# Rotary attention of a hybrid layer: eight groups as a straight program, and the first group's row maxima inside the projection

### Which function is being tuned?

```python
# x: (1, 1024, 512), 32 heads of 16, everything in float32
def attention_fwd(x, wq, wk, wv, wo, n_heads=32):
    xq, xk, xv = [(x @ w.T).reshape(B, T, n_heads, hd) for w in (wq, wk, wv)]
    xq, xk = rotary_pos_emb(xq), rotary_pos_emb(xk)
    scores = jnp.einsum('bqhd,bkhd->bhqk', xq, xk) * hd ** (-0.5)
    scores = jnp.where(causal[None, None], scores, NEG_INF)
    probs = jax.nn.softmax(scores.astype(jnp.float32), axis=-1)
    out = jnp.einsum('bhqk,bkhd->bqhd', probs, xv).reshape(B, T, C)
    return out @ wo.T

x = x + attention_a(_layernorm(x), wq, wk, wv, wo)
x = x + ffn(_layernorm(x), ...)
x = x + attention_b(_layernorm(x), ...)      # ALiBi, 32 query heads on 8 key heads of 128
x = x + ffn(_layernorm(x), ...)
```

### What does the change do?

The attention block becomes one straight program over the eight groups; the two spare groups in `parts`, their copies, loads and pieces are gone. A new class, `FirstMaxima`, takes the pieces of group 0 in the projection block: after each store of two token tiles, SyncE loads these tiles' columns of groups 0 and 1, and behind its own last transpose TensorE takes the pieces of group 0 in the order of query tiles. The maxima are split, transposed and written into the stack there too. The attention block starts with the first 18 pieces of group 1. For the room, the raw weights lie where the rows of groups 0 and 1 come later, `prod` and `rot` lie in the attention's output tile, the output weights lie in `xt_h`, and the layer norm of this stage has two PSUM banks and two buffers where it had three.

```diff
+A_BUFS = 4
+A_PARTS = 3
+A_ROWS = 6 * DA
+A_UNITS = GA * NT
+A_LINKS = 5
+A_TERMS = ((0, 0), (0, 1), (0, 2), (1, 0), (1, 1), (2, 0))
+A_PIECES = [(hh, i, c, span) for hh in range(GA) for i in range(NT) for c, span in enumerate(key_spans(i))]
+A_FIRST = sorted(A_PIECES, key=lambda piece: piece[1])
...
+    BANKS = (0, 1, 2, 3, 4, 5)
...
+        rows = sb("first_rows", [P, 4, GA * T], BF16)
+        self.rows = rows
+        self.q_st = [rows[:, 2 * b, :].rearrange("p (h t) -> p h t", h=GA) for b in range(2)]
+        self.k_st = [rows[:, 2 * b + 1, :].rearrange("p (h t) -> p h t", h=GA) for b in range(2)]
...
+    def raw_weights(self):
+        flat = self.rows[:, :, :].rearrange("p b n -> p (b n)").bitcast(F32)
+        return [flat[:, k * 3 * C:(k + 1) * 3 * C] for k in range(KC)]
+    def load_rows(self, queue, b, h, sides=(0, 1)):
+        cols = slice(2 * h * P, 2 * (h + 1) * P)
+        rows = [self.parts_dram[a].rearrange("(n g h d) t -> n g d h t", n=2, g=NGA, h=GA) for a in range(A_PARTS)]
+        for s, (qa, ka) in enumerate(A_TERMS):
+            at = slice(s * DA, (s + 1) * DA)
+            for dst, n, a in ((self.q_st[b], 0, qa), (self.k_st[b], 1, ka)):
+                if n in sides:
+                    queue.dma_start(dst[at, :, cols], rows[a][n, b][:, :, cols]
+                                    ).then_inc(self.loaded[1] if b else self.rows_in[h], 16)
+    def store_max(self, sp):
+        sp.wait_ge(self.credited["max_out"], 1 + 1)
+        for a in range(A_PARTS):
+            sp.dma_start(self.q_st[0][A_ROWS + a:A_ROWS + a + 1, :, :],
+                         self.max_rows[a * A_UNITS:(a + 1) * A_UNITS, :]).then_inc(self.max_in[0], 16)
...
+    def score_pieces(self, pe):
+        pe.wait_ge(self.made, 2)
+        for n, (hh, i, c, (k0, k1)) in enumerate(A_FIRST):
+            if hh == 0 and c == 0 and i % 2 == 0:
+                pe.wait_ge(self.rows_in[i // 2], 16 * 2 * len(A_TERMS))
+            if n >= len(self.BANKS):
+                pe.wait_ge(self.credited["piece_max"], 1 + n + 1 - len(self.BANKS))
+            out = self.ps[:, self.BANKS[n % len(self.BANKS)], 0:k1 - k0]
+            last_span = k1 == P * (i + 1)
+            last = pe.matmul(out, self.q_st[0][0:A_ROWS, hh, i * P:(i + 1) * P], self.k_st[0][0:A_ROWS, hh, k0:k1],
+                             start=True, stop=not last_span)
+            if last_span:
+                last = pe.matmul(out[:, k1 - k0 - P:k1 - k0], self.const["ident_bf"][:, :], self.mask[:, :],
+                                 start=False, stop=True)
+            last.then_inc(self.credited["piece_scored"], 1)
...
+    def max_of_pieces(self, dve):
+        for n, (hh, i, c, (k0, k1)) in enumerate(A_FIRST):
+            u = hh * NT + i
+            dve.wait_ge(self.credited["piece_scored"], 1 + n + 1)
+            dve.tensor_reduce(self.part_max[:, c, u:u + 1], self.ps[:, self.BANKS[n % len(self.BANKS)], 0:k1 - k0],
+                              AX.X, ALU.max).then_inc(self.credited["piece_max"], 1)
...
-        prod = sb("prod", [P, 2, 4, C // 2])
-        rot = sb("rot", [P, 2, 2 * C])
+        prod = o_all[:, 0:NT // 2, :].rearrange("p (b r) (a c) -> p b (r a) c", b=2, a=2)
+        rot = o_all[:, NT // 2:NT, :].rearrange("p (b r) c -> p b (r c)", b=2)
...
-            for b in range(2):
-                sp.wait_ge(stored[b], 16 * 6 * (NT // 4))
+                sp.wait_ge(stored[h % 2], 16 * 6 * (h // 2 + 1))
+                if h == 0:
+                    sp.wait_ge(weights.w_low, KC)
+                sides = (0, 1) if h + 1 < NT // 2 else (0,)
+                first.load_rows(sp, 0, h, sides)
+                first.load_rows(sp, 1, h, sides)
+            first.store_max(sp)
+            sp.wait_ge(first.max_in[0], 16 * A_PARTS)
+            sp.wait_ge(first.loaded[1], 16 * 2 * len(A_TERMS) * (NT // 2))
...
+            pe.wait_ge(rot_done, NT)
+            pe.wait_ge(v_done, NT)
+            first.score_pieces(pe)
+            first.turn_max(pe)
...
+            act.wait_ge(stored[1], 16 * 6 * (NT // 4))
+            first.load_rows(act, 0, NT // 2 - 1, (1,))
+            first.load_rows(act, 1, NT // 2 - 1, (1,))
...
+            first.max_of_pieces(dve)
+            first.split_max(dve)
+            first.take_max(dve)
...
-            load(0, 0, slice(0, GA // 2), half_loaded)
-            load(0, 0, slice(GA // 2, GA))
-            load(1, 1)
             load_wo(0)
             load_wo(1)
-            for a in range(A_PARTS):
-                rows = parts_dram[a].rearrange("(n r) t -> n r t", n=2)
-                sp.dma_start(rows[:, C:C + 2 * GA * DA, :], rows[:, 0:2 * GA * DA, :]).then_inc(copied, 16)
-            sp.wait_ge(max_out, 1 + 1)
-            store_max(0)
-            sp.wait_ge(copied, 16 * A_PARTS)
-            with sp.Fori(0, NGA // A_BODY) as it:
-                for g in range(A_BODY):
-                    sp.wait_ge(scored, count(S, it, max(0, g - 1), 0))
-                    load((g + 2) % A_BODY, A_BODY * it + g + 2)
-                    sp.wait_ge(max_out, count(1, it, g + 1, 1))
-                    store_max((g + 1) % A_BODY)
-            for b in range(A_BODY):
-                sp.wait_ge(loaded[b], 16 * 12 * (3 if b < 2 else 2))
-            sp.wait_ge(max_in[0], 16 * A_PARTS * 3)
+            for g in range(NGA - 1):
+                if g + 2 < NGA:
+                    sp.wait_ge(scored, count(S, max(0, g - 1), 0))
+                    load((g + 2) % A_BUFS, g + 2)
+                sp.wait_ge(max_out, count(1, g + 1, 1))
+                store_max((g + 1) % A_BUFS)
...
-                    pool.wait_ge(mixed, count(SETS, it, max(0, g - 1), 0))
-                    pool.tensor_tensor(gate_pool[:, g % 2:g % 2 + 1], const["neg_half"][:, 0:1],
-                                       const["neg_half"][:, 0:1], ALU.add)
-                    pool.tensor_copy(v4[g % 2][:, :, :, 0:DA],
-                                     v_all[:, :, bass.ds((A_BODY * it + g) * (GA * DA), GA * DA)]
-                                     .rearrange("p t (h d) -> p t h d", h=GA)).then_inc(v4_ready, 1)
+            for g in range(NGA):
+                if g >= 2:
+                    pool.wait_ge(mixed, count(SETS, g - 1, 0))
+                pool.tensor_copy(v4[g % 2][:, :, :, 0:DA],
+                                 v_all[:, :, g * (GA * DA):(g + 1) * (GA * DA)]
+                                 .rearrange("p t (h d) -> p t h d", h=GA)).then_inc(v4_ready, 1)
+                if g < 2:
+                    pool.wait_ge(v4_ready, count(1, g, 1))
+                    pool.memset(k_st[2 + g][A_ROWS:ROWS, :, :], 1.0).then_inc(ones_made, 1)
+                    pool.wait_ge(ones_made, 3 + g)
...
-            pe.wait_ge(made, 2)
-            pe.wait_ge(v4_zeroed, 4)
-            for n in range(NP):
-                piece(0, 0, n, FIRST_BANKS)
-            turn_max(0, 0)
             for n in range(pieces_before(SHIFT)):
-                piece(0, 1, n, PIECE_BANKS)
-            pe.wait_ge(ones_made, A_BODY)
-            with pe.Fori(0, NGA // A_BODY) as it:
-                for tau in range(A_BODY * S + 3):
-                    g, t = tau // S, tau % S
-                    if g < A_BODY:
-                        score(it, tau)
-                    for gg in range(A_BODY):
-                        for k in range(SETS):
-                            n = tau - (S * gg + A_SET_END[k] + 2)
-                            if 0 <= n < len(blocks_a(k)):
-                                mix(it, gg, k, n)
-                    if g < A_BODY:
-                        g, t = (tau + SHIFT) // S, (tau + SHIFT) % S
-                        for n in range(pieces_before(t), pieces_before(t + 1)):
-                            piece(it, g + 1, n)
-                        if t == MAX_AT:
-                            turn_max(it, g + 1)
-                    for gg, half in jobs_at(tau, 1):
-                        turn_rows(it, gg, half)
+                piece(1, n)
+            for tau in range(NGA * S + 3):
+                g, t = tau // S, tau % S
+                if g < NGA:
+                    score(tau)
+                for gg in range(NGA):
+                    for k in range(SETS):
+                        n = tau - (S * gg + A_SET_END[k] + 2)
+                        if 0 <= n < len(blocks_a(k)):
+                            mix(gg, k, n)
+                g, t = (tau + SHIFT) // S, (tau + SHIFT) % S
+                if g + 1 < NGA:
+                    for n in range(pieces_before(t), pieces_before(t + 1)):
+                        piece(g + 1, n)
+                    if t == MAX_AT:
+                        turn_max(g + 1)
+                for gg, half in jobs_at(tau, 1):
+                    turn_rows(gg, half)
...
-        parts_dram = [nc.dram_tensor(f"parts{a}", [2 * (C + 2 * GA * DA), T], BF16, kind="Internal").ap() for a in range(3)]
+        parts_dram = [nc.dram_tensor(f"parts{a}", [2 * C, T], BF16, kind="Internal").ap() for a in range(3)]
...
```

(169 more changed lines are left out.)

146 lines of the change are left out of this document (73 added, 73 removed).

### What did one profiled run look like?

How to read it: one execution, slowest core, us unless ns; L and a number is a source line. 1 busy time by engine, 2 the same in 40 slices (tenths; PEclk the granted TensorE clock), 3 DMA queues, 4 the chain that set the end, 5 groups by cost and what they waited for, 6 DMA issues and landing times. The chain is left out here.

```text
span 1736.0 us, 27172 instructions
## 1 busy us (share of the span) xinstructions
PE 1560.1 (90%) x9208; PEld 1201.3 (69%) x9208; DVE 1161.5 (67%) x2897; ACT 826.5 (48%) x2097; POOL 365.9 (21%) x310
## 2 busy tenths in 40 slices
PE   3975599799979589999999999999999999999969
PEld 2752244344468478888888888888888888888757
DVE  5446477577756457767767867767767767767855
ACT  2550355456521245555555555555554655555521
POOL 3003000001020223133132232232232232322120
PEclk9985799899989689999999999999999999999979
DMA  3136354332310110010010010010010000000011
GB/s 138 37 93 117 58 63 50 39 38 38 51 44 0 61 37 19 7 37 13 13 37 13 13 37 7 19 37 7 19 37 5 22 26 13 25 1 1 1 43 49
DMA packets 39191, 59.41 MB, mean 34 GB/s; under 512 B 5878, under 2 KB 18422, under 8 KB 39030
## 3 DMA queue, kind: packets, MB, share of 16 engines
q1 hardware_dynamic: 39054, 57.65, 14.8%
HBM read 49.03 MB, written 9.96 MB: 34 GB/s over the span
## 5 line engine op out<-in xcount | busy, mean ns | idle before, releaser
L1278 ACT ACTIVATE ab_prob<-ab_prob,ab_neg_max 128x128 f32<-128x128 f32 (+7 forms) x256 | 201.6, 788 | 245.4 <-DVE ab_neg_max L1348 244.2
L687 DVE TENSOR_REDUCE ra_part_max<-ps 128x1 f32<-128x512 f32 (+1 forms) x450 | 219.6, 548 | 92.9 <-PE ps L580 54.2
L1365 DVE TENSOR_TENSOR ab_pt_l<-ps,ab_pt_h 128x512 fp32r<-128x512 f32 x288 | 197.7, 687 | 71.3 <-ACT ab_pt_h L1306 70.4
L1348 DVE CUSTOM_DVE_ANT_0 ab_prob<-ps,rel 128x512 f32<-128x512 f32 (+3 forms) x256 | 150.3, 587 | 112.9 <-PE ps L52 112.4
L1306 ACT CAST ab_pt_h<-ps 128x512 fp32r<-128x512 f32 x288 | 171.6, 598 | 108.7 <-PE ps L1225 108.3
L675 ACT ACTIVATE ra_pt<-ps 128x1024 f32<-128x1024 f32 x128 | 130.1, 1023 | 176.1 <-PE ps L607 133.7
L50 PE MATMUL ps<-b_w_h,b_xt_h 128*128 128x512 f32 (+1 forms) x512 | 188.9, 369 | 16.3 <-DVE ab_v_l L1385 13.7
L1225 PE MATMUL ps<-ident,ab_prob 128*128 128x128 f32 x1152 | 173.5, 273 | 2.5 <-DVE ab_qt_l L1357 1.2
L52 PE MATMUL ps<-b_w_h,b_xt_l 128*128 128x512 f32 (+1 forms) x512 | 175.6, 343 | 0.0
L51 PE MATMUL ps<-b_w_l,b_xt_h 128*128 128x512 f32 (+1 forms) x512 | 175.2, 342 | 0.0
L1373 DVE TENSOR_SCALAR ab_prob<-ab_prob,ab_recip 128x128 f32<-128x128 f32 (+7 forms) x256 | 166.0, 649 | 9.1
(11 more groups left out here) (185 smaller groups left out, 3513.9 us busy)
## 6 DMA issues: line engine op xcount, KB each, us to landing
ab_raw<-in_wqkv SPq DMA_DIRECT2D x28, 384.0 KB, 3.6
ab_raw<-in_wbo SPq DMA_DIRECT2D x32, 256.0 KB, 2.6
ra_q_st<-parts SPq DMA_DIRECT2D x54, 128.0 KB, 6.3
ra_k_st<-parts SPq DMA_DIRECT2D x54, 128.0 KB, 6.9
parts<-pa_stage SPq DMA_DIRECT2D x24, 256.0 KB, 3.3
a_raw<-in_wa SPq DMA_DIRECT2D x4, 768.0 KB, 10.0
f_raw<-in_wf SPq DMA_DIRECT2D x8, 324.0 KB, 4.0
x<-in_x SPq DMA_DIRECT2D x8, 256.0 KB, 5.6
```

The costliest lines, as they stand in the source:

```text
L687: dve.tensor_reduce(part_max[:, c, u:u + 1], ps[:, banks[n % len(banks)], 0:k1 - k0], AX.X, ALU.max).then_inc(piece_max, 1)
L1278: act.activation(prob[:, t % 2, h, 0:w], prob[:, t % 2, h, 0:w], ACT.Exp, bias=neg_max[:, t % 2, h, pieces_per_head(t % NT) - 1:pieces_per ...
L1348: dve.tensor_tensor_reduce(out=prob[:, t % 2, h, k0:k1], in0=ps[:, n % 2, a:b], in1=const["rel"][:, SLIDE - i * P + k0:SLIDE - i * P + k1] ...
L1365: dve.tensor_tensor(pt_l[:, n % PT, :], ring_bank("p", u, j), pt_h[:, n % PT, :].bitcast(F32), ALU.subtract).then_inc(emptied, 1)
```

### What were the times without the change?

| | before |
|---|---|
| time, median of 3 | 1734.89 us (1734.73 to 1735.58) |
| profiled execution | 1737.81 us, span 1736.0 us |
| PE busy | 1560.1 us (90%) |
| DVE busy | 1161.5 us (67%) |
| ACT busy | 826.5 us (48%) |
| POOL busy | 365.9 us (21%) |
| granted TensorE clock, mean | 0.955 |

### Did it help?

The kernel now needs 2.6% less time.

| | before | after |
|---|---|---|
| time, median | 1735.24 us (1734.73 to 1736.56) | 1690.01 us (1689.20 to 1692.34) |
| ratio, 95% interval | 1 | 0.974 (0.9724 to 0.9757) |
| span of the profiled execution | 1736.0 us | 1687.1 us |
| PE busy | 1560.1 us | 1540.0 us |
| granted TensorE clock, mean | 0.955 | 0.969 |

45 us faster; between the two profiled spans lie 48.9 us, as the profiled execution before was one of the longer ones (1737.8 us) and the one after one of the shorter (1689.3 us). The forecast was 1689 us, between 1676 and 1704.

The account below looks back on a forecast made before the run. Bound by latency in front of the rotary attention and by TensorE inside it. Front -26, seam -14, tail -8 and layer-norm cost +2 sum to -46 us: 1689 us, between 1676 and 1704.

Parts of the forecast that it names:

- Front: Before the rotary attention: group 0's rows loaded and first maxima taken during the projection bring the first score 26 us earlier.
- the cost of the projection: In the projection stage: the layer norm has two banks where it had three, costing 2 us.
- The way to the other side: Projection row loads delay SyncE's stores; unrepeated code starves engines, 0.35 us on each of 160 steps: about 1745 us; slower 0.03.
- Seam: Between the two loop iterations: a straight program saves 12 us, and about 2 us more of slow clock.
- Tail: Last 23 or so attention steps: without 66 pieces for nonexistent groups, a step takes 1.2 us, saving 11, perhaps 8 us.

### Why was the prediction right in its sum, and where its terms missed?

**What made the kernel faster.** More than half of the gain is work for two groups of heads that do not exist, 29 us. The kernel before copied their rows in DRAM (three copies issued at 151.7 us and moving until 191.2), and the maxima rows of the first real group came through the same queue only behind them. With the first maxima left at the head of the attention block but without these copies, the stretch from the projection's last staging copy to the first exponential fell from 67.6 to 50.1 us: 17.5 us. And the kernel before computed 66 maxima pieces (scores of one query tile, and their row maxima) for them, under 23 of its last 26 steps: putting these back into the new kernel cost 11.4 us in its last two groups, and took it from a ratio of 0.974 to 0.981. Next comes the seam, the passage between the two iterations of the old loop, 12.3 us. The step that the change is named after, the first maxima inside the projection, shortened the stretch from 50.1 to 40.8 us, 9.3 us. But the projection itself ends 6.5 us later, as it also does when the maxima are moved back and only the room made for them stays (133.7 us, against 132.7 after and 126.2 before). So that step is worth some 3 us net, an estimate (9.3 - 6.5); no run had the old projection without the copies. The copies, the pieces and the move were each measured by themselves; of the seam, the drain and the part of the loads were.

**Front, forecast 26 us for the first score less 2 us of cost.** The waits were read rightly: loads that could overlap the projection, and a maxima-row DMA stuck in the queue. (The first maximum came at 142.6 us and not at 144.4, the start of a row that holds 44 of the 48; nothing hangs on it.) From the last staging copy to the first score it took 66.1 us before and 39.4 after, 26.7 less, so that term was right by size. The forecast did not tell apart what belongs to the copies and what to the overlap; the run without copies does, 17.5 to 9.3. That small rows wait behind large transfers ahead of them in one queue agrees with the Trainium skill ("DMA: Bandwidth & Descriptors", "Queues, rings and completion order"), by which descriptors are consumed in ring order on each DMA engine; here the wait was 17.02 us with the copies and none without. It was no lack of bandwidth: the DMA share was 0.15 meanwhile, and 84 of the rows' 96 packets were through 21 us before the last 12, which moved just behind the last packet of the copies.

**The step that failed: the cost of the projection.** It was put at 2 us, for two PSUM banks instead of three. It was 6.5 us, and the first score came at 172.07 us where the forecast had 168 (166 and the 2 us of cost). The forecast priced the banks and overlooked a memset on another engine. GpSimd fills the ones rows for 7.41 us from 38.54 us on, in the middle of the layer norm, and VectorE's normalising op took 3.21 and 3.22 us beside it where it takes 0.53 alone. TensorE, waiting for it, fell to a granted clock of 0.50 from 42 to 48 us. With the memsets held back until the layer norm was over, the clock stayed at 1.00, the projection ended 4.1 us earlier and the kernel took 1686.1 us, ratio 0.9704. What is left is 2.4 us, near the forecast's 2; that it is the banks was not tested by itself. The Trainium skill ("SBUF — State Buffer", "Who interferes with whom") says that a `tensor_scalar` in a two-port mode and a GpSimd instruction exclude each other for a whole instruction, and that an op with at most one SBUF input outside such a mode is untouched. The trace agrees with both halves: the stretched ops end at 42.50 and 46.24 us, just behind the two memsets (42.2 and 45.95, if they share their 7.41 us evenly), and the subtraction with one operand in PSUM right beside them stayed at 0.68 us. The trace of the kernel before already had the same op stretched beside GpSimd's weight split:

```profile
35.52 3.50 POOL L106 TENSOR_TENSOR a_w_l<-a_raw,a_w_h 128x1536 fp32r<-128x1536 f32 x1 [7.59 <-ACT a_w_h L101]
...
36.57 2.73 DVE L157 TENSOR_SCALAR an_xn<-x,an_mean_var,an_rstd 128x512 f32<-128x512 f32 x1
```

So this term could have been foreseen.

**The way to the other side, that row loads hold back the stores and unrepeated code starves the engines.** The first half took place. SyncE issued 24 loads from 125.06 to 136.2 us, and the last store started at 136.27 us though its tile was staged at 132.7. With half of these loads moved behind it, the stretch to the first exponential was 3.9 us shorter, and the kernel took 1686.7 us. The forecast had no such delay in it; that its stretch from the last copy to the first score (39.8 us) still met the measured 39.4 means that other parts of it were put too long, which is luck. The second half did not: a full group takes 34.01 us as straight code and 34.13 in the loop, and the 0.35 us a step that it was priced at had no row behind it.

**Seam, forecast 12 us and 2 of slow clock.** Measured 12.3 in all, clock included. The forecast named the idle time, the three draining steps and the slow restart together, and did not price them apart. The drain put back into straight code cost only 0.8 us, because of its 2.8 us the next group gave 2.0 back. The rest, 11.5 us, is by subtraction the loop's jump back: 8.67 us of idle time, and a restart at the slow clock (1.2 GHz, a granted clock of 0.50 while everything stood idle and after). Of the idle time, 5.1 us went when twelve row loads were issued four steps later. The 2 us of slow clock on top of the 12 were put too high: the group behind the jump took 34.26 us, against 34.13 for its neighbours.

**Tail, forecast 8 us.** The mechanism was right and the term too small: 11.5 us in the last two groups, and 1.0 more at the attention's end. The rate that the forecast worked out, 23 steps times 0.5 us, gives 11 us; the cut to 8 "with the ends counted" had no row behind it. A step of group 7 took 23.28 / 19 = 1.23 us, where 1.2 was forecast.

**The sum.** The misses cancel, so that 1689 us came within 1 us of the median is in part luck. In us of the profiled spans: front 20.3 instead of 24, seam 12.3 instead of 14, tail 12.5 instead of 8, other groups 1.4 and the later stages 2.4 instead of nothing. The last is no effect of the change that could be shown: from the last exponential to the end, kernels with the same code behind the attention took between 1256.6 us and 1264.7 us.

### What carries over to other kernels?

Look first for work done for the sake of a loop's regular shape: two padded groups cost 29 us here, most of it because their copies stood in a queue ahead of 24 KB that everything waited for. A DMA share of 0.15 does not mean that a small transfer gets through: look at what stands before it in its queue. When work moves into an earlier stage, list what it brings on every engine and queue, also the memsets: 7.4 us of memsets on an idle engine cost 4.1 us, and twelve loads ahead of a store cost 3.9 us. At a jump back, keep the DMA engines quiet: moving twelve loads by four steps took the pause from 8.67 to 3.57 us.

### What did the runs show of the hardware that was not expected?

- A GpSimd memset (3.7 us each) stretched VectorE's 128x512 `tensor_scalar` from 0.53 to 3.21 us, and left a subtraction with one operand in PSUM at 0.68 us.
- Three copies of 512 KB within DRAM moved as 24 packets of 64 KB, two at a time, with a DMA share of 0.15. Of 24 KB queued behind them, 84 of 96 packets were through by 170.2 us and the last 12 only at 191.2.
- At the loop's jump back all of TensorE, VectorE and ScalarE stood idle, 8.67 us with 16 full DMA engines and 3.57 us with quiet ones; the same traffic beside straight code (DMA share 1.10) caused no idle time. Two packets of instructions moved in each pause, the first 4.9 us into it beside the loads and 0.5 us into it without them.
- A drained pipeline was nearly free: three steps without new scores cost 2.8 us and gave back 2.0 in the next group, where the clock stayed at 1.00 throughout.
